# Four transformer layers run as one pipeline instead of one after the other

### What does this kernel compute?

```python
x = L0_attn_x                                        # (32, 256, 128), f32
xn = _layernorm(x)
x = x + _L0_attn_ref(xn, ...) + _L0_ffn_ref(xn, ...)  # attention; attention over heads + 8 experts
xn = _layernorm(x)
x = x + _L1_attn_ref(xn, ...) + _L1_ffn_ref(xn, ...)  # causal attention; silu(gate) * up, hidden 384
xn = _layernorm(x)
x = x + _L2_attn_ref(xn, ...) + _L2_ffn_ref(xn, ...)  # attention; top 2 of 8 experts + shared expert
xn = _layernorm(x)
x = x + _L3_attn_ref(xn, ...) + _L3_ffn_ref(xn, ...)  # causal attention; one expert per batch
return x
```

### What does the change do?

All layers become one pipeline. Layer l starts its step -4 while layer l-1 is in step 28, so that five steps of two neighbouring layers coincide. In such a step the words of both layers are merged, on every engine, by their place in TensorE's order; words of the newer layer at its steps below 1 are put a quarter of a step later (`LAG`). ScalarE loads batch m of a layer once batch m of the layer before is stored. The three PSUM tiles are handed on across layers, with one set of semaphores. Waits that protect a buffer at the start of a layer name the layer before (`passed`). Weights of layers 2 and 3 are loaded in 8 pieces, at steps 2 to 9 of the layer between. Two buffers of layer 0 (`x1b`, `x1`) move from `rt` to `shared`. The instructions of a full step, and their order, stay as they are.

```diff
+LAG = 0.25
+FIRST_CHUNK, CHUNKS = 2, 8
...
+def places_in_step(l, order):
+
+    tensor, own = ORDER[l].split(), order.split()
+    if not set(own) & set(tensor):
+        return [((i + 0.5) / len(own), l, word) for i, word in enumerate(own)]
+    at, out = 1.0, []
+    for word in reversed(own):
+        if word in tensor:
+            at = min(at, (tensor.index(word) + 0.5) / len(tensor))
+        out.append((at, l, word))
+    return out[::-1]
+
+
+def words(orders):
+
+    for g in range(-4, NB * len(orders) + 1):
+        step = []
+        for l, order in enumerate(orders):
+            n = g - NB * l
+            if n == -4:
+                yield l, n, "begin"
+            if -4 <= n <= NB:
+                step += [(at, l, n, word) for at, l, word in places_in_step(l, order)]
+        for at, l, n, word in sorted(step, key=lambda entry: (entry[0] + (LAG if entry[2] < 1 and entry[1] > 0 else 0.0), entry[1])):
+            yield l, n, word
...
+def passed(engine, L, m, signal):
+
+    K, i = (L, m) if m >= 0 else (L.before, m + NB)
+    if K is not None:
+        sem, count = signal(K, i)
+        engine.wait_ge(sem, count)
...
-        B.x1b, B.x1, B.rT = B.rt[:, 0:2, :], B.rt[:, 2, :], B.sg[:, 0, 0:S]
+        B.x1b, B.x1, B.rT = B.shared[:, 1, 0:2, :], B.shared[:, 0, 2, :], B.sg[:, 0, 0:S]
...
+            def next_weights(m, p, t):
+
+                piece = m - FIRST_CHUNK
+                if l + 2 < len(layer_state) and 0 <= piece < CHUNKS:
+                    if piece == 0:
+                        sp.wait_ge(L.x_stored, NB * DMA)
+                    cuts = [WEIGHTS[l + 2][1] * i // CHUNKS for i in range(CHUNKS + 1)]
+                    a, b = cuts[piece], cuts[piece + 1]
+                    sp.dma_start(w_sb[l % 2][:, a:b], dram.w[l + 2][:, a:b]).then_inc(w_loaded[l + 2], DMA)
...
+        for l, n, word in words(SYNC_ORDER[:len(layers)]):
+            run, _ = layers[l]
+            if word != "weights":
+                run(n, word)
+            elif l > 0:
+                layers[l - 1][1](n, 0, 0)
...
-            pe.wait_ge(L.prepared, 2 if l == 0 else 1)
-            steps(step)
+            def begin():
...
+                pe.wait_ge(L.prepared, 2 if l == 0 else 1)
...
+        along(ORDER, [layer(L) for L in layer_state])
...
-            if l > 0:
-                act.wait_ge(layer_state[l - 1].x_stored, NB * DMA)
...
             def load(m, p, s):
...
+                passed(act, L, m - 3, lambda K, i: (K.xb_ready, i + 1))
+                if l > 0:
+                    act.wait_ge(L.before.x_stored, DMA * (m + 1))
+                need(act, L.x_loaded, DMA * m)
```

More of the change, by code:

```diff
@@ L97 @@
 STACKS = 3
-UNROLL = 6
+SYNC_ORDER = [
+    "stack place store",
+    "stack place store weights",
+    "stack place store weights",
+    "stack place store",
+]
 SCALAR_ORDER = [
@@ L129, in need @@
 def need(engine, sem, count):
[L131 to L138, removed]
-def works(n, batches_ahead):
[L143 to L153, removed]
@@ L156, in steps @@
-def steps(step):
-    for n in range(-4, NB + 1):
-        step(n, n % UNROLL)
-class Ring:
[L165 to L190, removed]
+    if count > 0:
+        engine.wait_ge(sem, count)
@@ new lines, in works @@
+def works(n, batches_ahead):
+    return 0 <= n + batches_ahead < NB
+def places_in_step(l, order):
[19 more added lines that the diff above has]
+            yield l, n, word
@@ new lines, in along, with by_word, run @@
+def along(orders, layers):
+    for l, n, word in words(orders[:len(layers)]):
+        layers[l](n, word)
+def by_word(l, begin, actions):
+    def run(n, word):
+        if word == "begin":
+            begin()
+            return
+        ahead, action = actions[word]
+        if works(n, ahead):
+            m = n + ahead
+            action(m, m % 2, (NB * l + m) % 3)
+    return run
+def passed(engine, L, m, signal):
+    K, i = (L, m) if m >= 0 else (L.before, m + NB)
+    if K is not None:
+        sem, count = signal(K, i)
+        engine.wait_ge(sem, count)
@@ new lines, with __init__, at @@
+class Ring:
+    def __init__(self, orders):
+        self.places, held, at = {}, [0] * RING, 0
+        for l, n, word in words(orders):
+            if len(word) > 1 and word != "begin" and word[0] != "V" and works(n, AHEAD[word[0]]):
+                slot = at % RING
+                self.places[l, n + AHEAD[word[0]], word[0], int(word[1:])] = (slot, held[slot])
+                held[slot] += 1
+                at += 1
+    def at(self, L, m, name, k):
+        return self.places[L.l, m, name, k]
@@ L284, in build @@
         block = ctx.enter_context(nc.Block())
+        ring_at = Ring(ORDER[:layers])
+        tile_full = [sem(f"tile_full{i}") for i in range(RING)]
+        tile_read = [sem(f"tile_read{i}") for i in range(RING)]
         layer_state = []
@@ L290, in build @@
             L.l = l
+            L.before = layer_state[l - 1] if l > 0 else None
             L.causal = CAUSAL[l]
@@ L293, in build @@
             L.TE = TE
-            L.tile_full = [sem(f"{q}tile_full{i}") for i in range(RING)]
-            L.tile_read = [sem(f"{q}tile_read{i}") for i in range(RING)]
             L.x_loaded = sem(q + "x_loaded")
@@ L343, in full @@
         def full(engine, L, m, name, k):
-            slot, before = L.ring.at(m, name, k)
-            engine.wait_ge(L.tile_full[slot], before + 1)
-            return ring[slot], L.tile_read[slot]
+            slot, before = ring_at.at(L, m, name, k)
+            engine.wait_ge(tile_full[slot], before + 1)
+            return ring[slot], tile_read[slot]
         def read(engine, L, m, name, k):
-            slot, before = L.ring.at(m, name, k)
-            engine.wait_ge(L.tile_read[slot], before + 1)
+            slot, before = ring_at.at(L, m, name, k)
+            engine.wait_ge(tile_read[slot], before + 1)
         dram = Names()
@@ L357, in build @@
         sync_program(nc, block, B, layer_state, read, dram, const, w_sb, xres, consts_loaded, w_loaded)
-        tensor_program(nc, block, B, layer_state, ring, pOZ, pY, c, ident, identb, cb, consts_loaded, cleared, constb_ready, w_loaded, read)
+        tensor_program(nc, block, B, layer_state, ring, ring_at, tile_full, tile_read, pOZ, pY, c, ident, identb, cb, consts_loaded, cleared, constb_ready, w_loaded, read)
         scalar_program(nc, block, B, layer_state, full, read, dram, xres, pOZ)
@@ L381, in load_weights, with layer, stack_part @@
             else:
-                sp.dma_start(w_sb[l % 2][:, 0:n], dram.w[l]).then_inc(w_loaded[l], DMA)
+                sp.dma_start(w_sb[0][:, 0:WEIGHTS[0][1]], dram.w[0]).then_inc(w_loaded[0], DMA)
+        load_weights(0)
+        if len(layer_state) > 1:
+            load_weights(1)
         sp.dma_start(const[:, :], dram.const).then_inc(consts_loaded, DMA)
         sp.dma_start(B.staged, dram.constb).then_inc(consts_loaded, DMA)
-        for L in layer_state:
+        def layer(L):
             l, last = L.l, L.l == len(layer_state) - 1
[L389 to L394, removed]
+            def stack_part(p, t, part):
                 for other in range(PARTS):
@@ L398, in stack @@
                     sp.dma_start(B.KS[t][slot_rows(other, part), :, :], B.parts[:, p, 1, part, :]).then_inc(L.stacked[p], DMA)
[L400 to L427, removed]
@@ L429, in _, with stack, place @@
-            steps(step)
-            sp.wait_ge(L.x_stored, NB * DMA)
+            def stack(m, p, t):
+                passed(sp, L, m - 3, lambda K, i: (K.pv_done, K.TE * (i + 1)))
+                sp.wait_ge(L.hi_ready, m + 1)
+                stack_part(p, t, 0)
+                sp.wait_ge(L.mid_ready, m + 1)
+                stack_part(p, t, 1)
+                sp.wait_ge(L.parts_ready, m + 1)
+                stack_part(p, t, 2)
+            def place(m, p, t):
+                read(sp, L, m, "T", 0)
+                for part in range(2):
+                    sp.dma_start(B.QS[t][ROW_MAX + part:ROW_MAX + part + 1, :, :], B.nmT[:, p, part, :])\
+                        .then_inc(L.max_placed, DMA)
@@ new lines, in store @@
+            def store(m, p, t):
+                sp.wait_ge(L.residual_done, m + 1)
+                need(sp, L.x_stored, DMA * m)
+                if last:
+                    dst = dram.out[bass.ts(m, S), :].rearrange("(b p) d -> p b d", p=P)
+                    sp.dma_start(dst, B.xo[:, p, :].rearrange("p (b d) -> p b d", d=D)).then_inc(L.x_stored, DMA)
+                else:
+                    dst = xres[bass.ds(m, 1), :, :].rearrange("a p t -> (a p) t")
+                    sp.dma_start(dst, B.xo[:, p, :]).then_inc(L.x_stored, DMA)
@@ L434, in m_tiles @@
+            return by_word(l, lambda: None, {"stack": (2, stack), "place": (1, place), "store": (-1, store)}), next_weights
+        layers = [layer(L) for L in layer_state]
+        for l, n, word in words(SYNC_ORDER[:len(layers)]):
[4 more added lines that the diff above has]
+                layers[l - 1][1](n, 0, 0)
```

(124 more changed lines are left out.)

9 lines of the change are left out of this document (3 added, 6 removed).

### What does the profiler show before the change?

How to read it: one execution, slowest core, us unless ns; L and a number is a source line. 1 busy time by engine, 2 the same in 40 slices (tenths; PEclk the granted TensorE clock), 3 DMA queues, 4 the chain that set the end, 5 groups by cost and what they waited for, 6 DMA issues and landing times.

```text
span 4037.2 us, 76839 instructions
## 1 busy us (share of the span) xinstructions
PE 3445.5 (85%) x28932; PEld 2537.3 (63%) x28932; DVE 2738.7 (68%) x5417; ACT 1942.1 (48%) x3203; POOL 1393.7 (35%) x1677
## 2 busy tenths in 40 slices
PE   3888888888867999999599999999999996999998
PEld 2555555555545767776467777777777775777776
DVE  5777777777745666666476666666667655777775
ACT  1455555454543555555244444444444443666665
POOL 8888888788722212111101001010010002222221
PEclk8999999999988999999799999999999998999999
DMA  2111111111112222222211111111111102222221
GB/s 81 41 41 41 41 43 44 45 44 44 37 55 68 67 69 67 66 70 59 69 38 33 42 30 37 37 33 42 30 37 37 30 16 60 74 74 74 73 74 48
DMA packets 367968, 202.98 MB, mean 50 GB/s; under 512 B 26736, under 2 KB 366832, under 8 KB 367216
## 3 DMA queue, kind: packets, MB, share of 16 engines
q1 hardware_dynamic: 345072, 181.29, 16.2%
q10 hardware_dynamic: 22528, 16.79, 1.4%
HBM read 28.10 MB, written 16.78 MB: 11 GB/s over the span
## 4 chain that ended last, share of the span: by engine, by line
PE 56%; DVE 21%; ACT 10%; issue 8%; DMA 1%; SPq 1%; ACTq 0%; DVEq 0%; POOL 0%
PE ring L468 40%; PE pOZ L468 7%; DVE nm L1031 6%; PE pY L468 6%; ACT prob L781 3%; DVE rt L938 3%; PE ring L568 2%; DVE xb L1082 2%; ACT g L841 2%; ACT wsel L841 1%; DVE rt L934 1%; ACT sg L830 1%; DVE acc L1082 1%; DVE qk L943 1%; ACT L781 1%
## 5 line engine op out<-in xcount | busy, mean ns | idle before, releaser
L1031 DVE TENSOR_REDUCE nm<-ring 128x4 f32<-128x1024 f32 (+1 forms) x896 | 1087.9, 1219 | 334.4 <-PE ring L468 319.3
L781 ACT ACTIVATE prob<-ring 128x1024 f32<-128x1024 f32 x896 | 908.5, 1032 | 652.2 <-PE ring L468 642.8
L468 PE MATMUL ring<-KS,QS 126*128 126x256 bf16 x4096 | 612.8, 266 | 53.1 <-DVE nm L1031 21.0
L468 PE MATMUL ring<-QS,KS 128*128 128x256 bf16 (+1 forms) x4096 | 591.2, 260 | 69.7 <-DVE acc L1082 29.8
L468 PE MATMUL ring<-xnT,w_even 128*128 128x256 f32 x2176 | 529.2, 391 | 38.8 <-DVE nm L1031 19.3
L468 PE MATMUL ring<-constb_sb 128*128 128x256 bf16 x2048 | 481.8, 276 | 41.5 <-ACT prob L781 14.8
L468 PEld LDWEIGHTS ring<-KS,QS 126*128 126x128 bf16 x4096 | 368.7, 101 | 199.7 <-issue 51.3
L468 PEld LDWEIGHTS ring<-QS,KS 128*128 128x128 bf16 x4096 | 355.2, 98 | 217.1 <-issue 73.7
L468 PE MATMUL pOZ<-prob,V 128*32 128x256 f32 (+1 forms) x8192 | 481.1, 358 | 3.7 <-ACT prob L781 3.5
L468 PEld LDWEIGHTS ring<-xnT,w_even 128*128 128x128 f32 x2176 | 408.0, 196 | 110.2 <-DVE nm L1031 28.0
L1281 POOL TENSOR_TENSOR parts<-res,parts 128x512 bf16<-128x512 f32 x128 | 148.7, 1162 | 673.1 <-ACT parts L765 673.1
(11 more groups left out here) (178 smaller groups left out, 5259.9 us busy)
## 6 DMA issues: line engine op xcount, KB each, us to landing
QS<-parts SPq DMA_DIRECT2D x1152, 64.0 KB
KS<-parts SPq DMA_DIRECT2D x1152, 64.0 KB
xres<-xo SPq DMA_DIRECT2D x96, 128.0 KB, 1.9
x<-xres ACTq DMA_DIRECT2D x96, 128.0 KB, 2.0
x<-x_dram ACTq DMA_DIRECT2D x32, 128.0 KB, 2.1
QS<-nmT SPq DMA_DIRECT2D x256, 8.0 KB, 1.8
out_dram<-xo SPq DMA_DIRECT2D x32, 128.0 KB, 2.0
w_even<-w_dram SPq DMA_DIRECT2D x1, 4038.0 KB, 12.8
```

The lines of the kernel that those rows point to most:

```text
L468: return pe.matmul(out, lhsT, rhs, start=start, stop=stop, skip_group_check=loose)
L781: act.activation(B.prob[:, k % PROBS, :], tile[:, :], ACT.Exp, scale=SCALE).then_inc(done, 1)
L1031: dve.tensor_reduce(B.nm[:, b, h0:h0 + heads], tile[:, :].rearrange("p (h k) -> p h k", k=keys), AX.X, ALU.max, negate=True).then_inc(done, 1)
```

### How fast was the old version?

| | before |
|---|---|
| median of 3 runs | 4039.67 us (4039.38 to 4041.96) |
| the profiled execution | 4039.34 us, its span 4037.2 us |
| mean granted TensorE clock | 0.957 of full speed |
| busy: PE (matmul) | 3445.5 us, 85% |
| busy: DVE (VectorE) | 2738.7 us, 68% |
| busy: ACT (ScalarE) | 1942.1 us, 48% |
| busy: POOL (GpSimd) | 1393.7 us, 35% |
| the chain that ended last | PE 56%, DVE 21%, ACT 10%, issue 8% |

### Did it help?

Run time went down by 3.3%.

The changed kernel takes 3908.32 us (median, 3907.75 to 3908.83), against 4040.3 us for the kernel before in the same comparison: ratio 0.9673, 95% interval 0.9656 to 0.969. It is 132 us faster.

What follows compares the result with a forecast made beforehand. TensorE was taken as busy most of the time inside layers, with gaps at three boundaries. 4040 us, less 120 us of gaps, plus 15 us for merging, was given as about 3934 us, range 3900 to 3970 us.

Steps and rivals of the forecast that it cites:

- Boundaries: Three layer boundaries: TensorE's busy time, set at neighbouring layers' busy share, frees 36, 39 and 26 us, together 101 us.
- Clock: Three boundary stretches: a tenth to an eighth of about 185 us of matmul is clock, so another 20 us come back.
- The charge for merging: Five merged steps at each boundary: engines in one fixed order block one another, costing 5 us each, 15 us in all.
- 120 us of gaps: Three layer boundaries: 101 us freed at the neighbouring busy share plus 20 us of clock, about 120 us, not all won.
- Full steps: Inside the layers: the change leaves a full step as it is, so those stretches were left untouched.
- Weights: Boundaries: first load takes 13 us, within the gap; weights in pieces behind a full layer of work don't show.

### Why was the prediction right, and where it missed?

**The main cause.** The kernel became 132 us faster, and the largest part of it, about half, comes from the five emptying steps of one layer and the five filling steps of the next running together. With all other parts of the change kept and this overlap alone taken out, the kernel took 3971.97 us against 3908.32 us: 64 us. Of these, 63 us lie at the boundaries, about 48 of them idle time of TensorE and 14 its higher clock. The parts, from runs of single parts and from the time between fixed events of the traces:

| part | us | shown by |
|---|---|---|
| drain and fill of two layers in the same steps | 63 | overlap taken out |
| PSUM tiles used in turn across steps | 37 | that rule alone in the kernel before: 4002.6 us for 4039.49 |
| weights not beside the first load of a layer | 17 | weights later in the kernel before: 4022.45 us for 4039.49 |
| loads that wait for their own batch, not for the last store | about 12 | not tried alone: what is left at the boundaries without overlap, 37.5 - 7.9 - 17.9 us, with whatever else the rewriting brought |

The parts were taken in different kernels, so that their sum, 129 us, need not be the 132 us exactly.

**Boundaries: right in sum, in part by luck.** The prediction read the three stretches where TensorE was busy for only 88 of 140, 56 of 100 and 41 of 70 us, set the same work at the busy share inside the layers, and got 101 us of idle time, 20 us of clock, and 15 us of new stalls: 105 us won. Cut at the same events in both traces, the boundaries became 100.6 us shorter. This is the step that carries the forecast, and its number was 4% off. But 6 to 8 us of the 100.6 come from the turn of the PSUM tiles, which the prediction did not count; with each step of the changed kernel beginning at tile 0 again, as before the change, the boundaries won 94.4 us, 10% less than forecast. And the sum did not tell apart what the runs did: of the boundaries' time, 63 us need the overlap of the layers, 18 us came from moving weights, and about 12 us are left for the freed loads.

**Clock: right in size, from a guess.** The granted clock was 0.73 to 0.76 in these stretches, and 20 us were put down to it, as a tenth to an eighth of 185 us of matmul; this share was read from no row. Over the boundaries, in longer stretches than those that the prediction used, with the same matmuls, TensorE's busy time fell from 536.3 to 517.0 us, by 19.3 us, with the clock at 0.92 to 0.97 instead of 0.83 to 0.93. With the overlap taken out, TensorE was busy for 4.03 and then 2.08 us of 10 behind the drain of layer 0, and the clock was 0.62 and then 0.50. The Trainium skill describes this in "TensorE: Matmul & The Clock Gate", section "What's actually happening": an idle array is clocked at half its 2.4 GHz and comes back after sustained work. These stretches, down to 0.50 when TensorE was mostly idle and at 1.00 with the overlap, agree.

**The charge for merging: somewhat low, and not shown in its parts.** 15 us were charged for engines that block one another in a merged step. It was a guess. The measured 100.6 us against 120 us of gaps leaves 19 us for it, and 26 us when the turn of the tiles is left out of the gain (94.4 us). No run shows what this remainder is made of. How the words stand in the step matters: with the newer layer's words behind the older's, the kernel took 3929.16 us, 21 us more.

**Full steps: missed.** The prediction said that the change leaves a full step as it is and left these stretches untouched. The instructions and their order are indeed the same, but the buffers that they use are not. The kernel before began each step with PSUM tile 0; a step of layer 0 uses 29 tiles, of layer 1 20, of layer 2 32, all with a remainder of 2 by 3, so at each step's start a tile came round after two uses instead of three, and TensorE waited for its reader. In layer 2 that was 0.48 us in each step, named in the waits as the transpose of the attention sums waiting for VectorE's copy of the projection's tile. The change lets the turn go on, and the full steps of all layers became 27.3 us shorter. The rule alone in the kernel before gave 37 us (4002.6 for 4039.49 us), and the changed kernel without it took 3946.31 us, 38 us more, with the full steps of layers 0 to 2 back at 909.4, 574.5 and 1093.5 us; layer 3, whose 21 tiles divide by 3, gained nothing by the rule alone. This is nearly the whole of the difference between the 106 us forecast and the 132 us measured: boundaries 100.6 for 105, full steps 27.3 for 0, start 2.2 for 0. (The prediction's own sum, 4040 - 120 + 15, is 3935 and not 3934 us.) In layer 0 the gain came by another way than in layer 2. With the rule alone TensorE's idle time in the full steps of layer 0 stayed (176.0 and 177.8 us), as another wait took the place of the one that went, while its busy time for the same matmuls fell from 735.2 to 720.4 us, at a granted clock of 0.94 instead of 0.93; in layer 2 the clock was 1.00 in both, and 12.5 us of idle time went. The Trainium skill says, in "Perfetto Trace Analysis", section "Matmuls", that independent matmul groups should rotate through PSUM banks so that reading one overlaps the next group's matmuls; the wait that vanished in layer 2, 11.5 us in 24 steps, agrees.

**Weights: the reading was too quick.** The prediction counted the 13 us of the first load inside the gap, which was right for the sum. It did not ask what they were made of: 11 us of them came from the 4 MB of weights sent in the same microsecond. With the weights of layers 2 and 3 loaded later and in pieces, and nothing else changed, the kernel before took 4022.45 us for 4039.49. So part of what the change gave, 17 us, could be had in the kernel before by moving two transfers.

**Open.** The full steps of layer 3 became 1.5 us shorter in every kernel with shared tile semaphores and written as one pipeline, and by 0.0 us with the turn alone. Why is not known. Nor is it known why the clock in layer 0 is higher once the tiles go on in turn. A lag of zero between the layers was not tried on the chip, so what the quarter step itself is worth is not known.

### What carries over to other kernels?

A change that says "the steps stay as they are" is to be checked for buffers as well as for instructions: a pool of n tiles that is started again in each step can cost a wait per step where the number of tiles in a step is no multiple of n. The waits by line name it, but a wait that goes can be replaced by another, so the gain is read from the time of the same work, busy and idle apart. Where layers or phases follow one another, count TensorE's busy time in the drain and fill stretches against its share inside; here that difference, with 20 us for the clock and less 15 us for merging, gave 105 us, where 100.6 us were won, 6 to 8 of them by the turn of the tiles. Such a difference sizes all repairs of the boundary together and not one of them: overlapping the steps gave 63 us here. A phase's first loads should not be issued beside a transfer of megabytes that nobody needs yet.

### What did the runs show of the hardware?

A 128 KB load took 12.96 us when a 4038 KB transfer was issued in the same microsecond by another engine, and 2.05 us without it. It was 10.83 us beside a transfer of 3094.5 KB, and 2.01 us without. TensorE's granted clock was 0.62 and then 0.50 in a fill in which TensorE was busy for 4.03 and then 2.08 us of 10, and 0.52 in the next 10 us, where it was busy for 5.73 us; it was 1.00 at the same times with the work of a second layer, TensorE being busy for 7.07 to 9.81 us of 10. In the full steps of layer 0, with the same 5356 matmuls and the same idle time to 2 us (176.0 and 177.8), the clock was 0.93 or 0.94 by the order in which three PSUM tiles were used, and TensorE's busy time 735.2 or 720.4 us.
